# A sorted feed-forward stage in 27 blocks of 128 tokens in place of 15 of 256

## The diff under test

FB is halved, from 256 to 128 tokens, so FT, the tiles of 128 tokens in a block, falls from 2 to 1. BLOCKS becomes (2968 - 4) // 128 + 4 = 27 and LEVELS 24. Each block has half the transposes, half the columns in each up-projection matmul, half the down-projection matmuls, one row fetch and one store in place of two; it still fetches its expert's whole W1. The counts of one semaphore and the shape of one PSUM operand follow FT.

```diff
--- before.py
+++ after.py
@@ -36,7 +36,7 @@
 GROUP = 8
 RING = 4
 TOKENS = NB * S
-FB = 256
+FB = 128
 FT = FB // P
 BLOCKS = (TOKENS - E0) // FB + E0
 LEVELS = -(-TOKENS // FB)
@@ -1182,8 +1182,8 @@
                                       vector("L0_ffn_ln_beta").unsqueeze(1).to_broadcast(wide2), ALU.add
                                       ).then_inc(s_fn, 1)
                     dve.wait_ge(s_fd, j + 1)
-                    dve.wait_ge(s_fn, 4 * j + 2)
-                    dve.tensor_tensor(y, ps[:, 5 + j % 2, :].rearrange("p (t n) -> p t n", t=FT), y, ALU.add
+                    dve.wait_ge(s_fn, (2 + FT) * j + 2)
+                    dve.tensor_tensor(y, ps[:, 5 + j % 2, 0:FT * C].rearrange("p (t n) -> p t n", t=FT), y, ALU.add
                                       ).then_inc(s_fy, 1)
                     dve.wait_ge(s_fy, j + 1)
                     for t in range(FT):
@@ -1196,7 +1196,7 @@
                         dve.scalar_tensor_tensor(y[:, t, :], y[:, t, :], fmv[:, t, 0:1], vector("L0_ffn_ln_gamma"),
                                                  ALU.subtract, ALU.mult).then_inc(s_fn, 1)
                     dve.wait_ge(s_fr, j + 1)
-                    dve.wait_ge(s_fn, 4 * j + 4)
+                    dve.wait_ge(s_fn, (2 + FT) * (j + 1))
                     for t in range(FT):
                         mm = dve.scalar_tensor_tensor(x[:, t, C:2 * C], y[:, t, :], frstd[:, t:t + 1], x[:, t, C:2 * C],
                                                       ALU.mult, ALU.add)
```

## What the kernel has to compute

```python
def _L0_ffn_ref(hidden_states, W_router, W1, b1, Wo, bo, ln_gamma, ln_beta):
    x = hidden_states.reshape(-1, H)                     # H = 256, I = 1024, E = 4
    logits = x @ W_router
    expert_idx = jnp.argmax(logits, axis=-1)
    h = jnp.einsum('th,ehi->tei', x, W1) + b1
    h = jax.nn.gelu(h, approximate=False)
    onehot = jax.nn.one_hot(expert_idx, E, dtype=x.dtype)
    intermediate = jnp.einsum('te,tei->ti', onehot, h)
    y = intermediate @ Wo + bo + x
    y = _layer_norm(y, ln_gamma, ln_beta)
...
    h = h + _L0_attn_ref(_layernorm(h, axis=-1), L0_attn_w_qkv, L0_attn_w_out)
    h = h + _L0_ffn_ref(_layernorm(h, axis=-1), L0_ffn_W_router, ...)
    h = h + _L1_attn_ref(_layernorm(h, axis=-1), ...)
    h = h + _L1_ffn_ref(_layernorm(h, axis=-1), ...)
```

## Where the time went without the edit

| | before |
|---|---|
| median of 3 runs | 1773.35 us (1773.1 to 1776.36) |
| profiled execution: time, span | 1776.7 us, 1774.9 us |
| TensorE matmul busy | 1381.2 us, 78% |
| VectorE busy | 1051.4 us, 59% |
| ScalarE busy | 806.7 us, 45% |
| GpSimd busy | 340.1 us, 19% |
| the stage of the change: first to last matmul | 719.3 to about 936 us |
| DMA in the stretch 700 to 945 us | 25.09 MB, mean 102 GB/s |

### Profiler output for the unedited kernel

The page is one execution under the profiler, slowest core; times in us unless marked ns, Lnnn a source line. Parts: engine busy times, 40 slices in busy tenths (PEclk is TensorE's granted clock), DMA queues, the critical chain, the costliest instruction groups (busy, mean ns, idle before and its releaser), DMA issues. The chain is left out here.

```text
span 1774.9 us, 25299 instructions
## 1 busy us (share of the span) xinstructions
PE 1381.2 (78%) x8844; PEld 972.1 (55%) x8844; DVE 1051.4 (59%) x2381; ACT 806.7 (45%) x1706; POOL 340.1 (19%) x380
## 2 busy tenths in 40 slices
PE   4689888988988881899993399889789789609920
PEld 3556556656655540788882255556556556408820
DVE  5566675666666543133332267877878878516768
ACT  1255454454545640322220387777777778303300
POOL 0000100000010003355431000303203202225620
PEclk8899999999999985899996579897898897759965
DMA  4000011000001010444310121322322221028867
GB/s 158 1 6 30 19 41 32 22 28 21 31 19 40 29 43 17 142 128 132 123 41 18 35 54 42 103 72 70 102 68 68 78 67 60 26 100 268 266 203 242
DMA packets 140874, 135.07 MB, mean 76 GB/s; under 512 B 58945, under 2 KB 124934, under 8 KB 138569
## 3 DMA queue, kind: packets, MB, share of 16 engines
q1 hardware_dynamic: 125244, 88.46, 17.2%
q0 software_dynamic: 14928, 40.40, 6.8%
q10 hardware_dynamic: 576, 4.58, 0.7%
HBM read 78.89 MB, written 62.96 MB: 80 GB/s over the span
## 5 line engine op out<-in xcount | busy, mean ns | idle before, releaser
L756 DVE TENSOR_REDUCE negm<-ps 128x3 f32<-128x1113 f32 x128 | 168.2, 1314 | 79.5 <-PE ps L487 78.7
L642 ACT ACTIVATE pT<-ps 128x384 f32<-128x384 f32 x306 | 139.7, 491 | 158.1 <-PE ps L506 157.4
L1528 ACT ACTIVATE wide<-wide,negm 124x371 bf16<-124x371 bf16 x384 | 208.1, 632 | 3.4 <-DVE negm L1625 3.4
L1518 ACT CAST wide<-ps 124x372 bf16<-124x372 f32 x384 | 156.6, 492 | 56.7 <-PE ps L1363 55.6
L1625 DVE TENSOR_REDUCE negm<-wide 124x3 f32<-124x1113 bf16 x128 | 166.8, 1303 | 6.6 <-ACT wide L1518 6.5
L504 PE MATMUL ps<-wide 99*128 99x384 bf16 x384 | 131.2, 342 | 24.0 <-ACT pT L642 18.6
L484 PE MATMUL ps<-wide 96*128 96x371 bf16 x384 | 111.1, 338 | 29.3 <-DVE negm L756 28.0
L1376 PEld LDWEIGHTS ps<-cb,wide 124*124 124x124 bf16 (+1 forms) x1152 | 89.2, 154 | 54.0 <-issue 30.3
L1376 PE MATMUL ps<-cb,wide 124*124 124x124 bf16 (+1 forms) x1152 | 111.4, 246 | 8.1 <-DVE qr L1636 4.1
L379 POOL DMA_INDIRECT slots<-xg,slotu x96 | 95.8, 998 | 96.7 <-DVE slotu L1723 69.0
L1634 DVE COPY qr<-ps 124x744 bf16<-124x744 bf16 x128 | 68.8, 537 | 74.8 <-PE ps L1376 74.5
(11 more groups left out here) (303 smaller groups left out, 2881.4 us busy)
## 6 DMA issues: line engine op xcount, KB each, us to landing
wide<-parts SPq DMA_DIRECT2D x23, 640.0 KB, 4.8
wide<-w_expert SPq DMA_DIRECT2D x32, 384.0 KB, 3.9
slots<-cin SPq DMA_DIRECT2D x8, 1060.0 KB, 5.3
big<-slots SPq DMA_DIRECT2D x32, 265.0 KB, 4.4
parts<-zero SPq DMA_DIRECT2D x32, 256.0 KB
raw<-qkv_flat SPq DMA_DIRECT2D x24, 184.5 KB
halves<-xg SPq DMA_DIRECT2D x8, 512.0 KB
parts<-zero SPq DMA_DIRECT2D x32, 115.0 KB
```

Source lines behind the costliest of these rows:

```text
L642: act.activation(probs0[x % PROBS][:, t, :], ps[:, 3 + c % 2, 0:SP], ACT.Exp, scale=SCALE).then_inc(s_exp, 1)
L756: dve.tensor_reduce(negm[:, :, h], ps[:, 0:3, 0:S], AX, ALU.max, negate=True).then_inc(s_max, 1)
L1518: act.copy(rounded[:, x % 2, j, :], ps[0:HP, SCORED[j], 0:HQ]).then_inc(s_rnd, 1)
L1528: act.activation(probs[:, x % 2, j, 0:S], rounded[:, x % 2, j, 0:S], ACT.Exp, bias=negm[0:HP, j, x % H:x % H + 1], scale=1.0).then_inc(s_e ...
```

## Measured

Slower: a run takes 0.66% more time than it did.

| | before | after |
|---|---|---|
| median | 1775.87 us (1771.77 to 1778.55, 8 runs) | 1786.13 us (1781.63 to 1792.38, 8 runs) |
| ratio | 1 | 1.0066, 95% interval 1.0046 to 1.0085 |
| profiled execution, span | 1774.9 us | 1785.0 us |
| TensorE busy | 1381.2 us | 1367.5 us |
| feed-forward stage, first table operation to first operation behind its barrier | 695.95 to 956.27: 260.3 us | 688.95 to 966.96: 278.0 us |

The kernel became slower by 0.5 to 0.8%: the forecast direction, but about a third of the forecast 32 us.

What follows compares the result with a forecast made beforehand. The GpSimd row-fetch loop was to bound the stage, not TensorE alone: 27 blocks +40 us, last four blocks -4, start and tail -3, net +32 us as stated, thus 1805 us, range 1789 to 1821.

Steps and rivals of the forecast that it cites:

- the forecast 32 us: Whole kernel: the predicted net slowdown from halving the blocks, +32 us; slower was given 0.91.
- the loop: GpSimd, feed-forward stage: rows are fetched only after the store of the block four earlier; 10.5 us with blocks of 128.
- L + B: Feed-forward stage: two blocks need 10.5 + 8.3 us, a period of 9.4 us, 254 us for 27 blocks.
- B: TensorE work of one 128-token block: transposes, up-projection 4.5 us and down-projection 3.5 us, 8.3 us in all.
- The floor: Up-projection passes: the weight load sets a minimum, read from 135 ns at 4 columns and estimated at 140 ns.
- L: GpSimd legs to statistics, store, row fetch and landing: 1.2, 2.7, 3.0 and 3.6 us, 10.5 us in all.
- the blocks were to cost 40 us more: Feed-forward stage: 27 blocks at a period of 9.4 us take 254 us, 40 us more than before.
- the last four: Last four blocks of the stage: fewer GpSimd issues, -4 us.
- Start and tail: Start and tail of the stage: each loses an issue and half the vector work, -3 us.
- the full clock behind the first block: TensorE in the stage: only the start's lower clock was counted, and it was to stay; no further clock loss.
- The other side: Feed-forward stage: small passes at half of 221 ns, rows early, 7.4 us a block, about 1759 us; faster 0.05.
- GpSimd's own work: GpSimd in the stage: 8.2 us of its own work a block, held against a kernel time of about 1759 us.

## Looking back

### Why the prediction was wrong

**The main cause of the outcome.** The change makes TensorE's own work smaller, and the time is lost in waits for token rows. From the first up-projection to the last down-projection the kernel with blocks of 128 took 237.9 us and the kernel before 215.8 us, 22.1 us more. TensorE was busy 216.0 of 216.0 us before and 211.0 of 238.1 us after. Taken apart:

- work at full clock: 213.8 us (216.0 less 2.2 for the slow first block) against 199.2 us (211.0 less 11.8): -14.6 us;
- up-projections at a lowered clock: 2.2 against 11.8 us: +9.6 us;
- idle, nearly all of it on row fetches: 0 against 27.1 us: +27.1 us.

With the rows fetched five blocks ahead and all else of the change kept, the 27 blocks took 199.0 us and the kernel 1753.15 us, ratio 0.988 (0.9864 to 0.9896) against the kernel before. TensorE was then idle for 1.1 us of the 199.0. The waits and the clock that fell after them, and not the weight loads or the W1 traffic of 27 blocks, made the change slower.

**Right: the loop and its form.** The prediction said that the row fetch hangs behind the store of a block in GpSimd's program order, that this loop has the slack of one block, and that two blocks therefore take L + B, the loop and one block of TensorE work. The trace shows it: waits of 2.4 to 2.9 us in every second block, 1.9 us the last. One more memset of 0.97 us in the loop lengthened the wait from 2.37 to 3.34 us and the waits of the whole stage from 26.9 to 36.9 us; the kernel went from 1786 to 1804 us, of which the stage holds 9.8 us. That run also made GpSimd late for the block behind (a second wait of 0.80 us), so two blocks grew from 17.25 to 19.07 us and not by one memset alone. In the kernel before, with its loop just as long as its block, the memset lengthened two blocks by 0.95 us and the kernel by 0.2% (0.04 to 0.34%). Fetching the rows one block earlier in the kernel before changed nothing (ratio 1.0006, 0.9993 to 1.002), as its TensorE did not wait.

**Wrong: the size of B, the TensorE work of one block.** An up-projection was put at 4.5 us, 140 ns for each of 32 passes; it took 3.74 us, 117 ns. A block of TensorE work was thus 7.25 us and not 8.3. The floor was read from a group of 96 passes with 4 columns, busy 13.0 us, 135 ns each. That group mixes two clocks. Its last twelve passes, and the 36 of the first 400 us, ran like this:

```profile
670.50:673.30 2.80, 2.72 (x12) 2.63 (x12) 0.02 (x1) 0.00 (x0) 0.00 (x0) 0.50 0.37 101
...
L460 PE MATMUL ps<-wt,cv 128*128 128x4 f32 x36 | 4.4, 252 | 0.1
```

2.72 us for 12 is 227 ns each, at a granted clock of 0.50; 4.4 us for 36 is 122 ns each. The mean of the group was taken for a property of the weight load, though 13 of the 135 ns were the clock.

**Wrong: the size of L, the loop from the end of a down-projection to the rows of the fourth block behind.** The loop was put at 10.5 us; it took 9.7 us. In one loop its legs were 1.2, 2.5, 2.7 and 3.2 us against the 1.2, 2.7, 3.0 and 3.6 us of the sum. The store of one 128-row half is issued in 1.06 us, where the first of two took 1.32 us, the variance's power took 0.57 in place of 0.85 us, and a row fetch released the transposes after 3.2 us, where one loop of the kernel before had shown 3.6.

Both enter the same sum: (9.7 + 7.25) / 2 = 8.5 us a block and not 9.4, 24 us less over 27 blocks. This is the step that failed. Against the terms of the forecast: the blocks were to cost 40 us more, less 4 for the last four (which ran without waits, at 7.25 us); they cost 12.5 us more at full clock and 9.6 us more by the lowered clock. Start and tail were put at -3 us and came out at -4.4 us. The terms of the forecast add up to +33 us for the stage (the text says 32); the first profile has +17.7.

**Missing: the clock.** The sum kept the full clock behind the first block. In two profiles of the change six and seven later up-projections took 4.9 to 6.4 us, 10 us in excess in each. That it hid almost half of the miss above is luck. The Trainium skill, TensorE: Matmul & The Clock Gate, section "Loop structure matters more than you think", says that a long wait for DMA between the matmuls lets the clock drop to its low level. The trace agrees in part: after a wait of 2.40 us the next 5.4 us had a granted clock of 0.72, and with the waits gone no up-projection behind the first exceeded 3.84 us; but in 735 to 772 us two waits of the same length (2.37 and 2.35 us) left it at 1.00. Why some waits lower it and others do not is not shown.

**Start and tail.** Forecast at -3 us together; from the first table operation to the first up-projection 24.2 us became 21.4, and from the last down-projection to the next stage 20.3 became 18.7: -4.4 us.

**The other side.** The prediction gave 1759 us for the case in which small passes run at half of 221 ns and the rows come early. They run at 117 ns, and with rows made to come early the kernel took 1753.15 us. GpSimd's own work, put at 8.2 us a block and held against that case, took 7.25 us from store to store, just as long as TensorE's block: the estimate was too high.

**What stays open.** The stage grew by 17.7 and 18.5 us in the two profiles of the change, the kernel by 0.66% and 0.75%, 12 to 13 us. What lies ahead of the stage, the same code in all, ended between 689.0 and 698.0 us over seven profiles (689.0, 693.7, 697.7 and 692.0 with blocks of 128; 696.0, 698.0 and 692.2 with 256), which is wide enough to cover the 5 us, but it is not shown that it does. In the first profile of the change it ended 7.0 us earlier than in the profile before, and what lies behind the stage took 818.0 us against 818.6: 17.7 - 7.0 - 0.6 is the 10.1 us between the two spans. With the added memset the kernel lost 8 us more than its stage, and that is open too. Whether the stage of an execution without the profiler loses less was not measured.

### What to carry to other kernels

When a block is made smaller, look for loops whose length is mostly fixed (issue slots, semaphores, the latency of a gather): in this kernel the block halved from 14.2 to 7.25 us of TensorE work, the loop only shrank from 14.2 to 9.7 us, and a prefetch that was deep enough no longer was. Count prefetch in time, not in blocks; smaller blocks free the buffers for it (here two 128-token blocks fit where one of 256 stood, and five blocks ahead turned +0.7% into -1.2%). And read the price of a small instruction from a stretch with the granted clock beside it, not from the mean of its group.

### What the runs showed of the hardware

- An f32 matmul pass over 128 columns with a new 128x128 weight load behind each one costs 117 ns at full clock (3.74 us for 32), over 256 columns 221 ns (7.07 us for 32): half the columns save almost half the time, 117 against 110.5 ns. Passes over 4 columns took 122 ns each (4.4 us for 36), so in this kernel fewer than 128 columns made a pass no cheaper.
- A gather of 128 names (512 bytes) lands 2.7 us after its issue, one of 128 rows (2 KB each) 3.3 us, one of W1 (1 MB) 6.0 us (medians of the change). The Trainium skill, DMA: Bandwidth & Descriptors, section "Anatomy of one DMA — SWDGE (gpsimd) path", gives each such DMA a fixed part of about 2.0 us, whatever its size, beside a part that grows with the bytes; the trace agrees in kind, 2.7 us for next to nothing, with GpSimd's own issue of 1.0 us counted in. The leg of the loop from the row fetch to the released transposes was 3.6 us with blocks of 256 and 3.2 us with 128: it hardly shrank with the block.
- The 27 gathers of W1 hardly held TensorE. In the change no wait for W1 is recorded; with the rows five blocks ahead, at 7.25 us a block, there are three, of 0.2, 0.3 and 1.1 us before a weight load.
